# Output pass of a fused graph kernel: guard and denominator rows by DMA from DRAM, eight tile buffers, a second clip on ScalarE in odd tiles

## The diff under test

The selection matmuls, the ScalarE copies of their results and the zero padding of `grows` are taken out. In the pass before, ScalarE copies each chunk's six rows (three guards, three inverse denominators) to a small buffer `linebuf` and stores them to a DRAM scratch `lines_d` of 6 x 4096. In the output pass the DMA queue of SyncE loads three of them, repeated over 128 partitions, into the guard buffers (two, in turn) and into `rden`. The tile buffers become eight: five where they were, two in `reg3`, where the guards were, and one in `reg4`; the guards go to `reg4`. In odd tiles ScalarE clips heads 0 and 1 and VectorE head 2; in even tiles nothing changes.

```diff
-GROUPS = 5
+GROUPS = 8
...
-        def tiles(t):
-
-            b = t % GROUPS
-            return work[:, b * HEADS * W:(b + 1) * HEADS * W]
+        def tiles(n):
+
+            b = n % GROUPS
+            size = HEADS * W
+            if b < 5:
+                return work[:, b * size:(b + 1) * size]
+            if b < 7:
+                return reg3[:, (b - 5) * size:(b - 4) * size]
+            return reg4[:, 2 * size:3 * size]
+
+        def guards_at(c):
+
+            return reg4[:, (c % 2) * HEADS * W:(c % 2 + 1) * HEADS * W]
...
+        def on_act(t):
+
+            return 2 if t % 2 else 1
...
+            def spread(first_row, c, dst):
+
+                return sp.dma_start(dst.rearrange("p (k i) -> p k i", k=HEADS),
+                                    lines_d[first_row:first_row + HEADS, c * W:(c + 1) * W].unsqueeze(0)
+                                    .to_broadcast([P, HEADS, W]))
+
+            def load_guards(c):
+
+                sp.wait_ge(s_line, 16 * (c + 1))
+                if c > 1:
+                    sp.wait_ge(s_clamp, (c - 1) * T)
+                    sp.wait_ge(s_relu, (c - 1) * T)
+                spread(0, c, guards_at(c)).then_inc(s_guards[c % 2], 16)
+
+            def load_dens(c):
+
+                if c:
+                    sp.wait_ge(s_nk, HEADS * c)
+                else:
+                    sp.wait_ge(s_mm["norm"], G * C)
+                spread(HEADS, c, rden).then_inc(s_dens, 16)
+
             for n in range(MLOADS // 2, C * G):
                 load_masks(n)
+            load_guards(0)
+            load_guards(1)
             for n in range(RING_OUT, C * G):
                 load("out", n)
+                if n % G == 6:
+                    c = n // G
+                    load_dens(c)
+                    if c and c + 1 < C:
+                        load_guards(c + 1)
...
             def guard_rows(c):
                 act.wait_ge(s_nturn, c)
-                act.activation(grows[:, at(c, W, -W, W)], bank[3 if c < C else 0][0:SCORES, :], ACT.Copy).then_inc(s_nrow, 1)
+                if c > 1:
+                    act.wait_ge(s_line, 16 * (c - 1))
+                act.activation(linebuf[:, :], bank[3 if c < C else 0][0:SCORES, :], ACT.Copy).then_inc(s_nrow, 1)
+                act.wait_ge(s_nrow, c)
+                act.dma_start(lines_d[:, (c - 1) * W:c * W], linebuf[:, :]).then_inc(s_line, 16)
...
-            def first_clamp(n):
+            def first_clamps(n):
 
                 c, t = n // T, n % T
                 if t == 0:
-                    act.wait_ge(s_ggk, c + 1)
+                    act.wait_ge(*guards_loaded(c))
                 if n >= GROUPS:
                     act.wait_ge(s_used, n + 1 - GROUPS)
-                act.activation(tiles(n)[:, 0:W], guard(c, 0), ACT.Relu, bias=ne0[:, t:t + 1]).then_inc(s_relu, 1)
...
+                elif n >= 5:
+                    act.wait_ge(s_mm["norm"], G * C)
+                for k in range(on_act(t)):
+                    last = act.activation(tiles(n)[:, k * W:(k + 1) * W], guard(c, k), ACT.Relu,
+                                          bias=(ne0, ne1)[k][:, t:t + 1])
+                last.then_inc(s_relu, 1)
...
-                    if t == 10 and c + 1 < C:
-                        keep_guards(c + 1)
...
-                    if t == 30:
-                        keep_dens(c)
                     if n + 1 < C * T:
-                        first_clamp(n + 1)
+                        first_clamps(n + 1)
...
             def take_chunk(c):
 
                 dve.wait_ge(s_used, c * T)
-                dve.wait_ge(s_rrk, c)
+                dve.wait_ge(s_dens, 16 * c)
...
-                for k in range(0 if negatives else 1, HEADS):
+                for k in range(0 if negatives else on_act(t), HEADS):
...
-                    if g == 1 and c + 1 < C:
-                        spread_guards(c + 1)
                     if c and g == 2:
-                        if c + 1 < C:
-                            pe.wait_ge(s_ggk, c + 2)
                         gates("out", c)
...
-                    if g == 6:
-                        spread_dens(c)
```

More of the change, by code:

```diff
@@ L87, in over_chunks, with build @@
         body(c, False)
-def build(nc, x_d, rows_d, cols_d, diag_d, w_d, gru_d, col_d, row_d, masks_d, out_d):
+def build(nc, x_d, rows_d, cols_d, diag_d, w_d, gru_d, col_d, row_d, masks_d, lines_d, out_d):
     with ExitStack() as ctx:
@@ L129, in build @@
         ne0 = sb("ne0", [P, T])
-        pick = sb("pick", [SCORES, SCORES * P])
+        linebuf = sb("linebuf", [SCORES, W])
+        ne1 = sb("ne1", [P, T])
         b2all = sb("b2all", [P, P])
@@ L210, in build @@
         vm = reg3[:, N // 2:N // 2 + T * VCOLS // 2].bitcast(BF16)
-        def tiles(t):
-            b = t % GROUPS
-            return work[:, b * HEADS * W:(b + 1) * HEADS * W]
+        def tiles(n):
[8 more added lines that the diff above has]
+            return reg4[:, (c % 2) * HEADS * W:(c % 2 + 1) * HEADS * W]
         def guard(c, k):
-            return reg3[:, ((c % 2) * HEADS + k) * W:((c % 2) * HEADS + k + 1) * W]
+            return guards_at(c)[:, k * W:(k + 1) * W]
+        def on_act(t):
+            return 2 if t % 2 else 1
         nmask = reg3[:, 6 * W:7 * W]
         slow = reg3[:, 7 * W:8 * W]
-        grows = reg4[0:SCORES, :]
         spare = ring[:, RING_OUT * UNIT:G * UNIT]
@@ L264, in build @@
         s_slow = sem("out_negative_steps")
-        s_gg, s_ggk, s_rr, s_rrk = sem("guards_spread"), sem("guards_kept"), sem("dens_spread"), sem("dens_kept")
+        s_line = sem("rows_stored")
+        s_guards, s_dens = [sem(f"guards_loaded{i}") for i in range(2)], sem("dens_loaded")
         s_nk, s_es = sem("out_sums_kept"), sem("edge_support")
@@ L297, in build, with guards_loaded @@
         PARTS = ("edge", "out")
-        GUARD_BANKS, DEN_BANKS = (4, 6, 7), (5, 6, 7)
+        def guards_loaded(c):
+            return s_guards[c % 2], 16 * (c // 2 + 1)
         block = ctx.enter_context(nc.Block())
@@ L375, in _ @@
             pool.memset(ones[:, :], 1.0).then_inc(s_pc, 1)
-            pool.memset(grows[:, N:N + W], 0.0).then_inc(s_pc, 1)
-            pool.wait_ge(s_pc, 3)
+            pool.wait_ge(s_pc, 2)
             pool.affine_select(out=ident[:, :], in_=ident[:, :], compare_op=ALU.not_equal, fill=1.0,
@@ L580, in _ @@
             keep_norm(C)
[L583 to L601, removed]
             def keep_edge_support(c):
@@ L613, in store @@
                               res.rearrange("p (t f) -> p t f", f=P)).then_inc(s_store, 16)
-            def first_clamp(n):
+            def first_clamps(n):
                 c, t = n // T, n % T
                 if t == 0:
-                    act.wait_ge(s_ggk, c + 1)
+                    act.wait_ge(*guards_loaded(c))
                 if n >= GROUPS:
                     act.wait_ge(s_used, n + 1 - GROUPS)
-                act.activation(tiles(n)[:, 0:W], guard(c, 0), ACT.Relu, bias=ne0[:, t:t + 1]).then_inc(s_relu, 1)
-            keep_guards(0)
-            first_clamp(0)
+                elif n >= 5:
[4 more added lines that the diff above has]
+                last.then_inc(s_relu, 1)
+            first_clamps(0)
             for c in range(C):
@@ L670, in _ @@
                 dve.memset(wconst[:, WINDOWS + b:WINDOWS + b + 1], float(WINDOWS - b))
-            dve.wait_ge(s_pc, 4)
+            dve.wait_ge(s_pc, 3)
             dve.tensor_scalar(offdiag[:, :], ident[:, :], -1.0, 1.0, ALU.mult, ALU.add)
             dve.tensor_copy(ident_r[:, :], ident[:, :])
[L674 to L677, removed]
+            s.inc(dve.tensor_reduce(select[:, :], ident[:, :].rearrange("p (q m) -> p m q", q=Q)[:, 0:ECOLS, :],
+                                    AX.X, ALU.add))
             dve.wait_ge(s_const, 16 * 5)
@@ L1034, in _ @@
             s.link(last)
-            dve.tensor_scalar(ne0[:, :].unsqueeze(2), e6[:, :].rearrange("p (t e) -> p t e", e=SCORES)[:, :, 0:1],
-                              -1.0, None, ALU.mult)
+            for k, ne in enumerate((ne0, ne1)):
+                dve.tensor_scalar(ne[:, :].unsqueeze(2),
+                                  e6[:, :].rearrange("p (t e) -> p t e", e=SCORES)[:, :, k:k + 1],
+                                  -1.0, None, ALU.mult)
             ev = e6[:, :].rearrange("p (t e) -> p t e", e=SCORES)
@@ L1135, in clamps @@
                 if t == 0:
-                    dve.wait_ge(s_ggk, c + 1)
+                    dve.wait_ge(*guards_loaded(c))
                 if n >= GROUPS:
                     dve.wait_ge(s_used, n + 1 - GROUPS)
+                elif n >= 5:
+                    dve.wait_ge(s_mm["norm"], G * C)
                 s = Steps(dve, s_slow, SLOW_STEPS, n)
                 if negatives:
+                    if n == 0:
+                        dve.wait_ge(s_mm["norm"], G * C)
                     dve.wait_ge(*loaded("out", c, t // Q))
@@ L1213, in _ @@
             pe.wait_ge(s_const, 16 * 5)
-            pe.wait_ge(s_pc, 4)
```

(4 more changed lines are left out.)

## The program it belongs to

```python
def _gat_head(h, node_adj, edge_adj, W, a):
    hW = h @ W
    hp = (node_adj > 0).astype(hW.dtype) @ hW
    hm = (node_adj < 0).astype(hW.dtype) @ hW
    e_plus = leaky_relu(concatenate([hp, hm], axis=1) @ a, ALPHA)[:, 0]
    e_minus = leaky_relu(concatenate([hm, hp], axis=1) @ a, ALPHA)[:, 0]
    att = where(edge_adj > 0, e_plus[None, :], NEG_INF)
    att = where(edge_adj < 0, e_minus[None, :], att)
    att = softmax(att, axis=1)
    return att * edge_adj @ hW

edge_support = sum(_gat_head(...) for 3 heads) / 3
node_output = _gru_cell(edge_support, h, node_Wih, node_Whh, node_bih, node_bhh)
return de[:, None] * edge_output + dn[:, None] * node_output
```

## The kernel as it stood

| | before |
|---|---|
| median of 3 runs | 2293.94 us (2291.11 to 2295.59) |
| profiled execution, its own time | 2292.06 us |
| span of the profiled execution | 2290.3 us |
| mean granted TensorE clock | 0.961 |
| TensorE matmul busy (PE) | 1998.5 us, 87% |
| VectorE busy (DVE) | 1709.2 us, 75% |
| ScalarE busy (ACT) | 1205.2 us, 53% |
| output pass in the trace, first to last head matmul | about 1422 to 2268 us |

### Profiler output for the unedited kernel

How to read it: one execution, slowest core, us unless ns; L and a number is a source line. 1 busy time by engine, 2 the same in 40 slices (tenths; PEclk the granted TensorE clock), 3 DMA queues, 4 the chain that set the end, 5 groups by cost and what they waited for, 6 DMA issues and landing times.

```text
span 2290.3 us, 21565 instructions
## 1 busy us (share of the span) xinstructions
PE 1998.5 (87%) x7901; PEld 1189.9 (52%) x7901; DVE 1709.2 (75%) x2550; ACT 1205.2 (53%) x1306; POOL 1.3 (0%) x8
## 2 busy tenths in 40 slices
PE   2337998799978898799999698999999999989897
PEld 1226886688868888444444365434343434334343
DVE  4669887988678998666565534988787878697885
ACT  3445664566578898100000103767576667576673
POOL 0000000000000000000000000000000000000000
PEclk9999999899979999899999799999999999999999
DMA  9998997588847666498986584222221222122220
GB/s 391 429 427 336 346 344 282 201 323 322 323 142 253 241 237 239 173 335 300 326 302 252 227 299 138 90 88 78 78 86 68 95 74 83 69 97 74 78 74 10
DMA packets 75065, 476.80 MB, mean 208 GB/s; under 512 B 8145, under 2 KB 12242, under 8 KB 29906
## 3 DMA queue, kind: packets, MB, share of 16 engines
q1 hardware_dynamic: 70738, 473.36, 56.1%
q10 hardware_dynamic: 4224, 2.10, 0.3%
HBM read 439.77 MB, written 35.65 MB: 208 GB/s over the span
## 4 chain that ended last, share of the span: by engine, by line
PE 50%; DVE 14%; ACT 6%; issue 2%; DMA 0%; SPq 0%; DVEq 0%; ACTq 0%
PE bank L1534 21%; PE bank L1394 10%; DVE work L1176 6%; PE bank L1362 5%; PE bank L1468 5%; DVE work L1154 3%; PE bank L1484 2%; PE bank L1389 2%; ACT work L511 1%; PE bank L1417 1%; PE bank L1418 1%; ACT work L504 1%; DVE ring L922 1%; ACT work L507 1%; PE bank L1496 1%
## 5 line engine op out<-in xcount | busy, mean ns | idle before, releaser
L1534 PE MATMUL bank<-work,reg 128*128 128x512 f32 x1536 | 705.2, 617 | 51.1 <-DVE ring L1129 33.4
L1534 PEld LDWEIGHTS bank<-work,reg 128*128 128x128 f32 x1536 | 298.3, 197 | 450.0 <-issue 354.8
L1176 DVE TENSOR_TENSOR work<-work,ring 128x1536 f32<-128x1536 f32 x256 | 448.6, 1753 | 68.7 <-ACT work L649 68.4
L649 ACT ACTIVATE work<-work 128x1536 f32<-128x1536 f32 x256 | 377.2, 1474 | 13.5 <-DVE work L1154 13.5
L827 DVE TENSOR_TENSOR a_lo<-ring,a_hi 128x2048 fp32r<-128x2048 f32 x128 | 290.9, 2289 | 31.7 <-ACT a_hi L458 30.8
L1154 DVE TENSOR_SCALAR work<-reg,e 128x512 f32<-128x512 f32 x512 | 224.9, 482 | 87.5 <-PE bank L1534 73.7
L458 ACT ACTIVATE a_hi<-ring 128x2048 fp32r<-128x2048 f32 x128 | 244.2, 1913 | 79.1 <-PE bank L1334 79.1
L1362 PE MATMUL bank<-reg,ring 128*128 128x129 f32 x2048 | 244.0, 281 | 34.3 <-DVE ring L922 34.3
L622 ACT ACTIVATE work<-reg,ne 128x512 f32<-128x512 f32 x256 | 184.2, 720 | 154.1 <-PE bank L1534 154.0
L1362 PEld LDWEIGHTS bank<-reg,ring 128*128 128x128 f32 x2048 | 238.5, 197 | 39.3 <-DVE ring L922 29.4
L1394 PE MATMUL bank<-ring,reg 128*128 128x512 f32 x512 | 238.0, 608 | 0.0
(11 more groups left out here) (215 smaller groups left out, 1698.0 us busy)
## 6 DMA issues: line engine op xcount, KB each, us to landing
ring<-in_adj_units SPq DMA_DIRECT2D x320, 1024.0 KB, 5.0
ring<-in_adj_rows SPq DMA_DIRECT2D x32, 2048.0 KB, 17.0
masks<-work SPq DMA_DIRECT2D x64, 512.0 KB, 8.8
ring<-masks SPq DMA_DIRECT2D x64, 512.0 KB, 4.6
out<-ring ACTq DMA_DIRECT2D x8, 256.0 KB, 2.3
gru<-in_cells SPq DMA_DIRECT2D x1, 768.0 KB
wts<-in_weights SPq DMA_DIRECT2D x1, 640.0 KB
x<-in_x SPq DMA_DIRECT2D x1, 0.5 KB, 10.2
```

The source lines that it names most:

```text
L649: act.activation(tiles(n), tiles(n), ACT.Exp, scale=-1.0).then_inc(s_exp, 1)
L1176: dve.tensor_tensor(tv, tv, spread(ring[:, ring_at("out", g, q * W, W)], HEADS, 1), ALU.mult).then_inc(s_y, 1)
L1534: last = pe.matmul(bank[1 + k][:, :], h, tiles(c * T + t)[:, k * W:(k + 1) * W], start=t == 0, stop=t == T - 1)
```

## A guess before measuring

The prediction took TensorE to bound the output pass. Savings of 44 us (spreads), 38 us (idle time) and 15 us (stretched matmuls) summed to 97 us, hence 2197 us, range 2178 to 2238 us.

## Measured

Run time went down by 5.0%.

| | before | after |
|---|---|---|
| median | 2293.37 us (2291.11 to 2295.59, 4 runs) | 2177.87 us (2176.56 to 2180.01, 4 runs) |
| ratio to before | 1 | 0.9496, interval 0.9484 to 0.9507 |
| span of the profiled execution | 2290.3 us | 2174.6 us |
| first head matmul to the end of the last one | 1422.09 to 2268.12 us | 1417.31 to 2150.69 us |

The change made the kernel 115.5 us faster. It comes from the output pass and its start: from 0 to 1411 us, ahead of the pass, TensorE is busy 1183.14 us before and 1183.05 us after.

A forecast was written before the change was run, and what follows sets the result against it.

The forecast's parts named there:

- TensorE paces the output pass: Output pass, 1422 to 2268 us: TensorE sets the pace; ACT and VectorE stay below its 2.58 us per tile.
- The spreads' time, 44 us: Output pass: the 90 instructions spreading guard and denominator rows leave TensorE, saving 44 us, all on the chain.
- The matmul time regained, 15 us: Output pass head matmuls: of 46 us passed at lower clock or in waits, 15 us comes back with the idle time.
- The idle time, 38 us: TensorE gaps at chunk ends and the pass's start: 38 of 51 us go, without ScalarE's copies and with eight buffers.
- The clip, counted as no more than a move: 128 odd tiles: one clip moves from VectorE (loses 62 us) to ACT (gains 92 us); both stay below TensorE.
- The row loads, counted as no wait: Output pass: row loads issued most of a chunk ahead, no wait; if late, 14 us a chunk, about 2310 us.

## Afterwards

### Why the prediction was too high

The prediction had three terms: 44 us for the spreads' TensorE time, 38 us of idle time, and 15 us of matmul time regained with the idle time. The kernel became 115.5 us faster in place of 97.

**TensorE paces the output pass: right.** When 15 groups of three matmuls (90 instructions) were put back where the spreads stood, on 128 partitions and with nobody reading or waiting for their results, TensorE's busy time in the pass grew by 39.1 us and the kernel by 31.2 us, the difference being mostly shorter idle gaps (17.3 to 11.3 us in front of the head matmuls). A tile takes TensorE 2.58 us, and in the changed kernel TensorE is busy 721.91 of the 733.38 us of the pass.

**The spreads' time, 44 us: right as a row, and incomplete as a price.** Their own row before, 44.2 us, is gone. But with 6 partitions, as the spreads had, the put-back matmuls cost the kernel 54.1 us, not 31.2. Behind some of them the next head matmuls run at half clock: around one group the granted clock was 1.00 until the end of the group and 0.51 in the 2 us behind it, with TensorE busy throughout. The same matmuls on 128 partitions left the clock at 1.00 over the pass.

**The matmul time regained, 15 us: the step that failed.** The prediction read the 46 us by which the head matmuls exceeded 1536 x 0.43 us as time at a lower clock or in short waits, expected a third of it back along with the idle time, and gave the spreads no part in it. The trace before shows otherwise: with (1 - granted clock) x busy time summed over windows of 1 us, 31.8 us of TensorE's time were lost to the clock, 12.4 behind the chunk-end gaps, 2.3 at the start of the pass, and 17.1 in six dips (stretches of lower clock) that begin toward the end of a group of spreads or right behind it. One of the dips, before the change, by stretch; the spreads run from 1868.2 to 1871.5 us:

```profile
1866.00:1868.00 2.00, 2.00 (x6) 0.70 (x4) 2.00 (x3) 0.00 (x0) 0.00 (x0) 1.00 0.66 266
1868.00:1870.00 2.00, 2.00 (x6) 0.85 (x6) 1.14 (x3) 0.00 (x0) 0.00 (x0) 1.00 0.02 8
1870.00:1872.00 2.00, 2.00 (x4) 0.69 (x3) 0.00 (x0) 0.49 (x1) 0.00 (x0) 0.61 0.00 0
1872.00:1874.00 2.00, 2.00 (x3) 0.67 (x2) 0.00 (x0) 2.00 (x5) 0.00 (x0) 0.50 0.00 0
1874.00:1876.00 2.00, 2.00 (x4) 0.84 (x3) 0.90 (x1) 2.00 (x3) 0.00 (x0) 0.50 0.00 0
1876.00:1878.00 2.00, 2.00 (x5) 0.87 (x4) 1.92 (x4) 2.00 (x3) 0.00 (x0) 0.69 0.00 0
```

TensorE is busy throughout, and its clock is at half for some 7 us. After the change 2.6 us are lost to the clock in the whole pass. The head matmuls' busy time fell by 29.7 us (705.2 to 675.5), twice the 15 that were forecast; that term is the miss. Of the 18.5 us that the prediction lacked, 14.7 are this term; other matmuls of the pass give 5.9 (79.8 us less of busy time, less 44.2 and 29.7), the time outside the pass some 2 more, and the idle time gave 4.2 less than forecast.

**The idle time, 38 us: nearly right in size, wrong in cause.** It fell from 51.1 to 17.3 us, by 33.8. The prediction put the chunk-end gap down to ScalarE's wait for the spread denominators; it named the eight buffers beside it, and not the clip. With the DMA rows alone, on five buffers and with the clip on VectorE, that wait was gone and a gap of 4.57 us stayed (5.03 before). VectorE makes the gap: with five buffers and two clips in each tile it still has tiles to do when TensorE is done, and only then comes to the multiplications that free the banks. With five buffers and the clip moved the kernel took 2206.6 us, with eight buffers and the clip left on VectorE 2199.4 us, with gaps of up to 3.2 and 3.4 us there; with both it took 2177.9 us, and no gap at a chunk's end is over 1.8 us.

**The clip, counted as no more than a move: wrong.** It is worth 13.8 us with five buffers (2220.4 to 2206.6) and 21.5 us with eight (2199.4 to 2177.9), though VectorE's own time is below TensorE's over the pass (684.9 against 730.7 us with eight buffers and the clip on VectorE). What counts is where VectorE stands at the chunk's end: in that run it worked 23 us without a pause from its last cell step to the multiplications that free the banks, and TensorE idled up to 3.4 us there.

**The row loads, counted as no wait: right.** The one wait, 1.7 us, is VectorE's first clip, ahead of the pass; behind it VectorE waits 6.3 us for ScalarE's exponential all the same. Loads of 768 KB land within 11.0 us, and those for later chunks are issued tens of microseconds ahead of their use.

The main cause of the gain: TensorE paces the pass, and the change took from it the spreads (39.1 us at full clock), the half-clock stretches behind these, behind the gaps and at the pass's start (31.8 us, 2.6 left) and 32.8 us of idle time within the pass. These sum to 101.1 of the 112.65 us of the pass. The other 11.6 us are late starts of some 0.1 us that count as busy: by the start times of the matmuls, against a pace of 0.429 us and beyond idle time and lost clock, such delays come to 13.8 us before and 2.2 after. With the put-back matmuls on 6 partitions they are 7.8 us and on 128 partitions 2.2, so 5.6 us belong to the spreads; the rest goes with short waits of the head matmuls, which no run singles out. By parts, in the order in which they were tried, the DMA rows give 73.0 us (2293.4 to 2220.4), the clip 13.8 and the three further buffers 28.7.

Of the clock, the Trainium skill ("TensorE: Matmul & The Clock Gate", section "What's actually happening") says that the slow state is the default and that activity releases it. The trace agrees behind the gaps: the step at the chunk's end put two tiles later made gaps of up to 6.3 us, and the matmuls behind them ran at 0.50. The same page (section "HAM oscillation — how this bites in real kernels") puts the rule as one on idle gaps of TensorE; by that rule the run with spreads on 6 partitions would have kept its clock, and it did not. The measurement decides.

### What to carry to other kernels

A matmul that uses few partitions, such as a row spread by a selection matrix, can cost more than its columns (here 61.7 us in place of 39.1): look at the granted clock in the 2 us stretches behind it and at the starts of the matmuls around it, and price it with that. When an engine that is "below the pace" hands over buffers at a chunk's end, ask how many tiles it is ahead at that moment, not what its mean is; buffers and a lighter tile are needed together. Before a gap is put down to a wait, ask whether the engine that ends the gap was itself waiting.

### What the runs showed that was not expected

- Matmuls of 6 x 512 on TensorE are followed by the half clock without any idle time: 90 of them cost 61.7 us of busy time in the pass, 39.1 with 128 partitions; 17.0 us of the difference are the clock, 5.6 late starts. The run with 128 partitions also streams more data that is not zero, so which of the two counts for the clock was not told apart. Nor is every group followed by a dip: in the run with them put back on 6 partitions there is one behind the late group of each chunk but the first and behind the early group of the first, and none behind the other seven. What decides this is open.
- A gap of 6.3 us cost about 1.8 us at the lower clock, beside itself; gaps of 1.8 and of 2.5 us cost nothing that shows in the granted clock (1.00 in the stretch behind them). With five buffers and the clip moved, three of seven gaps of 3.2 us were followed by the half clock.
- Work that is added to TensorE ahead of a gap is partly paid by the gap: with the put-back matmuls, on 6 as on 128 partitions, the idle time in front of the head matmuls fell from 17.3 to 11.3 us.
